# A one-core vision block: reordered ScalarE, VectorE and GpSimd queues around the first norm, the group gate and the start of the expert loop

## The chip, the cores and the metric

The kernel runs on one core of one Trainium2 chip. The metric is device time in microseconds of one launch; times compared below are medians. The engines are called as in the profile: PE (TensorE), ACT (ScalarE), DVE (VectorE), POOL (GpSimd), SP (the queue that issues most DMAs). Each engine executes its own queue in order; they meet only through semaphores.

## The reference, cut to what matters

64 images give 16 patches each, 1024 tokens of width 192. After the embedding comes an attention layer over the 16 tokens of an image, then a mixture of experts with the two best of eight:

```python
h = layernorm(tokens(x)) @ W + b                        # 3840 -> 192
x = layernorm(h)
q, k, v = split(x @ W_qkv + b_qkv)
gw = softmax(gelu(v @ W_gp))                            # 49 groups
group_weight = gw @ gw.T
s = softmax((q @ k.T) * scale * group_weight)
h = h + (((1 - a) * s + a * group_weight) @ v) @ W_proj + b_proj
x = layernorm(h)
probs = softmax(x @ gate_w + gate_b)                    # 8 experts, top 2, renormalised
y = sum over the 2 of comb[e] * (gelu(x @ w1[e] + b1[e]) @ w2[e] + b2[e])
feats = clip(green_diag(clip(x @ v_w + v_b)))           # a recurrence over the 16 places
h = h + y + bk_scale * (feats @ out_w + out_b)
```

## The kernel before, in words

The tokens are held as 8 tiles of 128, in two halves (`f` = 0 and 1) of 4 tiles; most stages handle half 0 and then half 1. Products that must keep fp32 precision are made from a high part (rounded to a short type by a Copy) and a low part (the difference): `high_rows` and `high_w1` on ACT make high parts, `low_rows` and `low_x` on DVE, `low_parts` and `low_of_pair` on POOL the low ones. `low_of_pair` is an accumulating DMA that POOL issues.

The order of each queue is written out by hand. The places that matter here, in order of time:

- **First norm.** DVE makes `h` of a half and its statistics (`norm`, L897), ACT takes the square root (`deviation`, L588), DVE the reciprocal, and both write normalised rows (`norm_rows` on ACT, L592). PE transposes them (`turn_rows`, L1315) and ACT and DVE cut them into high and low parts (`high_rows` L620, `low_rows` L918). Between these ACT works through `high_w1` (L597): 16 Copies of 128x768 that turn expert weights into high parts, in the order of `HIGHS`, with no hurry. The weights of experts 6 and 7 (pair 3) are loaded at the start; those of pairs 0 and 1 are issued by SP after `t_sum` (the end of the embedding), those of pair 2 after `pe_vg` 2.
- **Projections and groups.** For each half PE makes three blocks of q and k in banks `b0`, `b1`, `b5` (L1339 to L1349; the first two are "the two large projections") and then values and group logits (L1376 to L1380, `pe_vg`). Before the change ACT copies `b0` and `b1` out (`take_q` L651, `take_k` L655); DVE copies `b5` (`low_heads` L929). The group gate goes ACT Gelu (L661), DVE less-max (L937, L938), ACT Exp (L666), DVE shares (L944 to L946), PE transposes (`turn_groups`, L1387). ACT loads a table at each change between Gelu and Exp. PE's second half waits for `b0` and `b1` to be copied out.
- **POOL in that stretch:** `low_parts` of the mixed weights (L366), two `low_of_pair`, two additions of 64x768 for the experts 6 and 7 (L408), two additions of 128x768 into `hb` (L414), and a further `low_of_pair`.
- **Routing.** DVE ranks the tokens, makes tables and combination weights (until L1134); POOL runs links 0 to 9 of the 16-link recurrence (`grow_chain`, three instructions each, L453 to L456; `ON_POOL` = 10) and then issues the gather of the rows of block 0 (L476); DVE takes the links from 10 on with two instructions each (L1142, L1143).
- **Start of the expert loop.** A block is 128 gathered tokens of one expert. PE: `turn_x` (transposes, L1502), `up` twice (L1514 to L1524, where L1523 and L1524 wait for DVE's `low_x` of the block, `v_xl`), `turn_h` (L1529), `down` (L1536, waits for DVE's `take_h`, `v_hgT`). ACT: `high_x` (L755) and `gelu` (L764). DVE runs `low_x(0)`, the last links, `low_x(1)`, `features` (12 small instructions, L1149 to L1162), reads a loop bound (`value_load`, L1208) and only then comes to `take_h(0)` (L1183). From there PE works block after block; results are scattered by POOL (L496).

PE runs matmuls of no use (`idle_work`, L1259) where it would otherwise stand still.

## Time and profile before

| what | us |
|---|---|
| median of 3 runs | 223.41 |
| lowest, highest | 222.92, 227.79 |
| the profiled execution | 223.47 |
| its span, first to last instruction | 221.4 |
| PE, DVE, ACT, POOL busy | 196.4, 132.6, 99.8, 99.7 |

The profiled execution is one launch under the hardware profiler; its 223.47 us are 2.1 us more than the span, which lie around the instructions. All positions below are microseconds from the start of the span. A timeline row gives start, duration, engine, line, operation, output<-input with shapes, a count where neighbours were merged, and in brackets the idle time of the engine before it and what ended that.

### The profile page before, as it was taken

How to read it: one execution, taken by the hardware profiler on the slowest of the kernel's cores; microseconds unless marked ns; L12 is line 12 of the kernel's file. 1: busy time of each engine (PE TensorE's matmuls, PEld its weight loads, DVE VectorE, ACT ScalarE, POOL GpSimd, SP SyncE). 2: the span in 40 equal slices, each digit the busy share in tenths (PEclk: the TensorE clock that was granted, in tenths of full speed). 3: DMA queues.
4: the chain of work that ended last, by engine and by line, in shares of the span. 5: the costliest groups of instructions: out<-in, count | busy, mean ns of one | idle time of the engine just before them, and what ended most of it. 6: DMA issues, size and time to landing. Idle time of an engine off the chain costs nothing.

```text
span 221.4 us, 4119 instructions
## 1 busy us (share of the span) xinstructions
PE 196.4 (89%) x1182; PEld 171.6 (77%) x1183; DVE 132.6 (60%) x426; ACT 99.8 (45%) x232; POOL 99.7 (45%) x121
## 2 busy tenths in 40 slices
PE   8899999859999987878787999999999999999830
PEld 8899997338887866733556899999999999999720
DVE  3699997876568887578652743444544444444500
ACT  0645371888998664232461143333433334433300
POOL 5000017549904704187625045566547646553340
PEclk9999999988999999587999999999999999999995
DMA  6999992998789599999210323223121432242100
GB/s 203 306 333 415 306 214 30 284 266 157 141 107 251 99 120 97 335 317 412 91 37 22 107 41 49 44 39 53 39 39 20 53 55 36 37 52 32 18 6 4
DMA packets 14023, 29.15 MB, mean 132 GB/s; under 512 B 2802, under 2 KB 6864, under 8 KB 14009
## 3 DMA queue, kind: packets, MB, share of 16 engines
q1 hardware_dynamic: 8248, 20.16, 29.1%
q0 software_dynamic: 5472, 8.02, 25.2%
q10 hardware_dynamic: 288, 0.79, 0.9%
q8 instruction: 9, 0.15, 0.3%
q14 instruction: 6, 0.04, 0.1%
HBM read 21.42 MB, written 3.54 MB: 113 GB/s over the span
## 4 chain that ended last, share of the span: by engine, by line
PE 48%; DVE 22%; ACT 11%; issue 5%; POOL 5%; DMA 5%; DVEq 0%; SPq 0%; POOLq 0%; ACTq 0%
PE psE L1536 17%; PE psT L1529 5%; DVE early L822 4%; DVE early L816 3%; PE psT L1514 3%; PE psT L1523 3%; PE psT L1520 3%; PE psT L1524 3%; PE psT L1517 3%; DVE early L830 3%; POOL qk L454 2%; DMA attn<-in_mult_w_dram 2%; DVE bn L899 2%; DMA xg<-hn_rows,gid 1%; PE bank L1559 1%
## 5 line engine op out<-in xcount | busy, mean ns | idle before, releaser
L1536 PE MATMUL psE<-attn,qk 128*128 x240 | 43.3, 330 | 2.8 <-DVE qk L1183 2.8
L1536 PEld LDWEIGHTS psE<-attn,qk 128*128 128x128 f32 x240 | 38.5, 190 | 4.1 <-issue 3.3
L764 ACT ACTIVATE qk<-psT 128x384 f32<-128x384 f32 x40 | 19.2, 480 | 45.6 <-PE psT L1529 45.6
L1183 DVE COPY qk<-psT 128x384 f32<-128x384 f32 x40 | 20.4, 553 | 13.1 <-PE psT L1529 12.4
L1282 PE MATMUL psT<-early,X 128*128 128x193 f32 (+1 forms) x128 | 22.2, 327 | 0.0
L1282 PEld LDWEIGHTS psT<-early,X 128*128 128x128 f32 (+1 forms) x128 | 21.1, 190 | 0.0
L1514 PE MATMUL psT<-w1p,xan 128*128 x40 | 17.6, 441 | 0.6 <-ACT xbb L756 0.4
L1167 DVE SCALAR_TENSOR_TENSOR xal<-bank,xan 128x128 fp32r<-128x128 f32 x21 | 6.1, 291 | 17.9 <-ACT xbb L756 17.0
L496 POOL DMA_INDIRECT out_dram<-g_sb,cur x7 | 11.1, 1581 | 11.9 <-DMA out_dram<-bw_sb,cur 3.9
L1529 PE MATMUL psT<-cst,qk 128*128 128x128 f32 x120 | 16.4, 273 | 0.0
L496 POOL DMA_INDIRECT out_dram<-bw_sb,cur x7 | 11.0, 1578 | 11.1 <-DMA out_dram<-g_sb,cur 8.0
L755 ACT ACTIVATE xan<-bank 128x128 fp32r<-128x128 f32 x21 | 5.8, 277 | 21.1 <-PE bank L1503 21.1
L1529 PEld LDWEIGHTS psT<-cst,qk 128*128 128x128 f32 x120 | 14.2, 140 | 0.9 <-issue 0.2
L366 POOL TENSOR_TENSOR qal<-attn,qah 128x384 fp32r<-128x384 f32 x1 | 1.5, 1470 | 28.5 <-ACT qbl L577 28.5
L1517 PE MATMUL psT<-w1p,xah 128*128 x40 | 13.7, 342 | 0.1
L1520 PE MATMUL psT<-w1p,xbh 66*128 x40 | 13.6, 340 | 0.0
L1523 PE MATMUL psT<-w1p,xal 128*128 x40 | 13.6, 340 | 0.0
L1524 PE MATMUL psT<-w1p,xbb 128*128 x40 | 13.4, 336 | 0.0
L476 POOL DMA_INDIRECT xg<-hn_rows,cur x11 | 10.9, 992 | 5.5 <-issue 2.6
L1259 PE MATMUL psT<-offb 128*128 128x512 bf16 x42 | 12.7, 453 | 0.8 <-issue 0.8
L604 ACT ACTIVATE w1p<-w1p 128x768 fp32r<-128x768 f32 x16 | 12.8, 832 | 0.5 <-ACT hn L594 0.5
L476 POOL DMA_INDIRECT xg<-hn_rows,gid x10 | 10.0, 1000 | 6.2 <-PE bank L1503 2.9
(347 smaller groups left out, 453.9 us busy)
## 6 DMA issues: line engine op xcount, KB each, us to landing
attn<-in_w_dram SPq DMA_DIRECT2D x8, 576.0 KB, 14.2
X<-in_pixels_dram SPq DMA_DIRECT2D x6, 512.0 KB, 11.3
w1p<-in_w_dram SPq DMA_DIRECT2D x4, 768.0 KB, 8.6
w1p<-in_w_dram SPq DMA_DIRECT2D x8, 384.0 KB, 9.1
w1p<-w1p POOLq DMA_DIRECT2D x4, 768.0 KB, 8.1
attn<-in_mult_w_dram SPq DMA_DIRECT2D x6, 480.0 KB, 10.6
w1p<-w1p POOLq DMA_DIRECT2D x3, 384.0 KB, 10.0
X<-in_pixels_dram SPq DMA_DIRECT2D x2, 384.0 KB, 8.0
```

The costliest lines, as they stand in the source:

```text
L476: pool.indirect_dma_start(rows[:, :], None, hn2_rows, bass.IndirectOffsetOnAxis(index, 0)).then_inc(landed, 16)
L496: pool.indirect_dma_start(out, bass.IndirectOffsetOnAxis(index, 0), rows[:, :], None, bounds_check=last_row, oob_is_err=False, compute_op= ...
L764: act.activation(hg.rearrange("p (c n) -> p c n", c=FC)[:, :, rows], (b0, b1)[part][:, 0:FH].rearrange("p (n c) -> p c n", c=FC), ACT.Gelu ...
L1183: dve.tensor_copy(hT[:, 3 * part:3 * part + 3, :].rearrange("p c n -> p (c n)"), (b2k, b3)[part][:, 0:FH]).then_inc(S["v_hgT"], 1)
L1282: pe.matmul(tview[:, t // 2, t % 2, 0:D + 1], X[0:k, c, tok(t)], weff[0:k, c, :], start=(i == 0 and t % 2 == 0), stop=(i == CHUNKS - 1), s ...
L1514: pe.matmul(dst, xan[:, :], piece(AH), start=True, stop=False)
L1517: pe.matmul(dst, xah[:, :], piece(AL), start=False, stop=False)
L1520: pe.matmul(dst, xbh[0:HI + 2, :], piece(BL, HI + 2), start=False, stop=False)
L1523: pe.matmul(dst, xal[:, :], piece(AH), start=False, stop=False)
L1524: pe.matmul(dst, xbb[:, :], piece(BH), start=False, stop=True).then_inc(S[f"pe_up{part}"], 1)
L1529: mm = pe.transpose((b2k, b3)[part][:, (c % 3) * P:(c % 3 + 1) * P], hg[:, c * P:(c + 1) * P], ident)
L1536: mm = pe.matmul(b4[:, 0:D], hT[:, c, :], w2s[:, bass.ds(e * FC + c, 1), :], start=(c == 0), stop=(c == FC - 1))
```

## The change

- ACT: `deviation(0)` and the first `norm_rows` stand directly behind `mixed_weights`, with `high_w1` 2 and 3 behind them; the counts of `high_w1` between the later steps are 1, 2 and 3 (before: 2 ahead, then 1, 1 and 2).
- DVE instead of ACT copies q and k of each half out of `b0` and `b1`; the semaphore `a_q` becomes `v_q`.
- POOL issues `low_of_pair(3)` ahead of `low_parts`, and `low_of_pair(0)` behind the additions of the experts 6 and 7.
- POOL runs 9 links of the recurrence, DVE one more.
- ACT runs one Gelu on a 128x1 tile behind the routing work, so that the table of the loop's Gelu is loaded there.
- DVE reads the loop bound ahead of `low_x(0)`, and runs `features` ahead of `low_x(1)`.

```diff
@@ -37,7 +37,7 @@
-ON_POOL, AT_FIRST = 10, 6
+ON_POOL, AT_FIRST = 9, 6
@@ -396,11 +396,10 @@  (gpsimd)
+            low_of_pair(3, AL, P)
             pool.wait_ge(S["v_hnb"], 1)
             low_parts(wga[:, :], wgb[:, :], gah[:, 0:VG], gal[:, 0:VG], gbb[:, 0:VG], gbl[:, 0:VG], "a_g1", "p_g1")
-            low_of_pair(3, AL, P)
-            low_of_pair(0, AL, P)
             pool.wait_ge(S["v_hnb"], 2)
             for e in THIN_POOL:
...
+            low_of_pair(0, AL, P)
             pool.wait_ge(S["s_bpr"], 16)
@@ -629,17 +629,16 @@  (scalar)
             high_w1(0, 2)
             mixed_weights()
-            high_w1(2, 4)
             deviation(0, 2)
             act.wait_ge(S["v_nmr"], 1)
             norm_rows(h, 0)
-            high_w1(4, 5)
+            high_w1(2, 3)
             high_rows(0, b7)
             deviation(1, 3)
-            high_w1(5, 6)
+            high_w1(3, 5)
             act.wait_ge(S["v_nmr"], 2)
             norm_rows(h, 1)
-            high_w1(6, 8)
+            high_w1(5, 8)
@@ -647,14 +646,6 @@  (scalar)
-            def take_q(f):
-                act.wait_ge(S["pe_qk"], 3 * f + 1)
-                act.activation(q0[:, cols[f]], b0, ACT.Copy).then_inc(S["a_q"], 1)
-
-            def take_k(f):
-                act.wait_ge(S["pe_qk"], 3 * f + 2)
-                act.activation(k0[:, cols[f]], b1, ACT.Copy).then_inc(S["a_q"], 1)
@@ -683,16 +674,12 @@  (scalar)
-            take_q(0)
-            take_k(0)
             high_rows(1, b4)
             group_gelu(0)
             take_values(0)
-            take_q(1)
             act.wait_ge(S["s_alpha"], 16)
             act.activation(sig[:, 1:2], sig[:, 0:1], ACT.Exp, scale=-1.0).then_inc(S["a_sig"], 1)
             group_exp(0)
-            take_k(1)
             group_gelu(1)
@@ -747,6 +734,7 @@  (scalar)
+            act.activation(warm[:, :], cst[:, C_ONE:C_ONE + 1], ACT.Gelu_apprx_tanh)
             act.wait_ge(S["v_emap"], 1)
@@ -946,10 +934,22 @@  (vector)
+            def take_q(f):
+                dve.wait_ge(S["pe_qk"], 3 * f + 1)
+                dve.tensor_copy(q0[:, cols[f]], b0).then_inc(S["v_q"], 1)
+
+            def take_k(f):
+                dve.wait_ge(S["pe_qk"], 3 * f + 2)
+                dve.tensor_copy(k0[:, cols[f]], b1).then_inc(S["v_q"], 1)
+
+            take_q(0)
+            take_k(0)
             low_heads(0)
             low_rows(1, b4)
             groups_less_max(0)
+            take_q(1)
             group_shares(0)
+            take_k(1)
             low_heads(1)
@@ -1201,11 +1201,12 @@  (vector)
             grow_chain(ON_POOL, 13)
+            middle = dve.value_load(nblk[0:1, 3:4], min_val=TOP * TOKENS // P // 2 - 4, max_val=EVEN // 2 - 4)
+
             low_x(0)
             grow_chain(13, PLACES)
+            features()
             low_x(1)
-            features()
-            middle = dve.value_load(nblk[0:1, 3:4], min_val=TOP * TOKENS // P // 2 - 4, max_val=EVEN // 2 - 4)
@@ -1355,7 +1356,7 @@  (tensor)
-                            pe.wait_ge(S["a_q"], i + 1)
+                            pe.wait_ge(S["v_q"], i + 1)
@@ -1382,13 +1383,13 @@  (tensor)
-                pe.wait_ge(S["a_q"], f + 3)
+                pe.wait_ge(S["v_q"], f + 3)
...
-                pe.wait_ge(S["a_q"], 2 * f + 2)
+                pe.wait_ge(S["v_q"], 2 * f + 2)
```

## Rows read from the trace of the kernel before

**Rows 1.** Part 4 of the page, the chain that ended last, shares by engine

```profile
PE 48%; DVE 22%; ACT 11%; issue 5%; POOL 5%; DMA 5%; DVEq 0%; SPq 0%; POOLq 0%; ACTq 0%
```

**Rows 2.** Timeline of ACT, 34 to 56 us: start, us, engine line, operation, tiles, idle before

```profile
43.67 1.58 ACT L604 ACTIVATE w1p<-w1p 128x768 fp32r<-128x768 f32 x2
...
52.34 1.56 ACT L604 ACTIVATE w1p<-w1p 128x768 fp32r<-128x768 f32 x2
...
54.77 0.59 ACT L623 ACTIVATE tah<-psE 128x512 fp32r<-128x512 f32 x1
```

**Rows 3.** Timeline of DVE, 34 to 56 us, same columns

```profile
53.59 0.68 DVE L931 COPY qk<-bank 64x512 f32<-64x512 f32 x1 [1.35 <-PE bank L1349]
...
55.86 0.69 DVE L921 TENSOR_TENSOR tal<-psE,tah 128x512 fp32r<-128x512 f32 x1 [0.88 <-ACT tbb L625]
```

**Rows 4.** Timeline of PE, 55 to 110 us

```profile
57.30 0.50 PE L1348 MATMUL psT<-tal,qah 128*128 128x512 f32 x1
...
62.48 0.60 PE L1387 MATMUL psT<-cst,attn 128*49 128x128 f32 x4
```

**Rows 5.** Timeline of ACT, 55 to 110 us

```profile
56.51 1.28 ACT L661 ACT_TABLE_LOAD   x1
...
65.72 0.37 ACT L666 ACTIVATE attn<-attn 128x196 f32<-128x196 f32 x1
```

**Rows 6.** Timeline of DVE, 55 to 110 us

```profile
58.56 1.24 DVE L938 TENSOR_TENSOR attn<-attn,gred 128x196 f32<-128x196 f32 x1
61.13 0.36 DVE L944 TENSOR_REDUCE gred<-attn 128x4 f32<-128x196 f32 x1 [1.33 <-ACT attn L666]
...
64.40 0.36 DVE L938 TENSOR_TENSOR attn<-attn,gred 128x196 f32<-128x196 f32 x1
...
67.11 0.69 DVE L968 TENSOR_TENSOR attn<-bank,cst 128x512 f32<-128x512 f32 x1
```

**Rows 7.** Timeline of POOL, 30 to 135 us

```profile
52.33 3.65 POOL L408 TENSOR_TENSOR w1p<-w1p 64x768 f32<-64x768 f32 x2 [0.17 <-DVE hn L914]
55.95 3.63 POOL L414 TENSOR_TENSOR hb<-attn,bpr 128x768 f32<-128x768 f32 x2
...
103.00 0.21 POOL L453 TENSOR_TENSOR qk<-qk 128x10 f32<-128x10 f32 x1
...
104.62 1.11 POOL L476 DMA_INDIRECT xg<-hn_rows,gid  x1 [0.64 <-POOL qk L456]
```

**Rows 8.** Timeline of PE, 106 to 142 us

```profile
107.95 0.33 PE L1502 MATMUL bank<-cst,xg 128*128 128x128 f32 x1 [0.54 <-DMA xg<-hn_rows,gid]
...
113.43 0.34 PE L1523 MATMUL psT<-w1p,xal 128*128 x1
...
115.44 0.27 PE L1503 MATMUL bank<-cst,xg 128*64 128x128 f32 x1
117.46 2.21 PE L1536 MATMUL psE<-attn,qk 128*128 x12 [1.75 <-DVE qk L1183]
```

**Rows 9.** Timeline of DVE, 106 to 142 us

```profile
106.39 0.26 DVE L1142 TENSOR_TENSOR qk<-qk 128x9 f32<-128x9 f32 x1
...
108.98 0.29 DVE L1167 SCALAR_TENSOR_TENSOR xal<-bank,xan 128x128 fp32r<-128x128 f32 x1 [1.14 <-ACT xbb L756]
...
112.59 0.29 DVE L1167 SCALAR_TENSOR_TENSOR xal<-bank,xan 128x128 fp32r<-128x128 f32 x1 [1.66 <-ACT xbb L756]
...
116.28 1.02 DVE L1183 COPY qk<-psT 128x384 f32<-128x384 f32 x2 [0.77 <-issue]
```

**Rows 10.** Timeline of ACT, 106 to 142 us

```profile
108.43 0.28 ACT L755 ACTIVATE xan<-bank 128x128 fp32r<-128x128 f32 x1 [7.43 <-PE bank L1503]
...
110.37 1.28 ACT L764 ACT_TABLE_LOAD   x1
```

**Rows 11.** DMAs issued at 37.1 to 38.5 us on tile w1p: issue to landing

```profile
DMA to landing us min/median/max: 5.0/7.4/8.7
```

**Rows 12.** Table by stretch, 89 to 92 us: PE busy (x instructions), PEclk, DMA share, GB/s

```profile
89.00:92.00 3.00, 2.48 (x12) 0.50 1.01 356
```

More of the change, by code:

```diff
@@ L270, in tower @@
         names = """s_cst s_gb s_tokb s_qkv s_wp s_bpr s_alpha s_gate s_sw d_b1 d_bias s_w2 s_bk v_weff a_sq
-            v_chain v_one v_acc t_sum t_beta a_w v_h p_hb pe_hT a_hT pe_qk a_q v_qk pe_vg a_vp a_gelu v_gsub
+            v_chain v_one v_acc t_sum t_beta a_w v_h p_hb pe_hT a_hT pe_qk v_q v_qk pe_vg a_vp a_gelu v_gsub
             a_gexp v_gw pe_gwT a_gwT pe_wvT a_wvT pe_wg a_wg pe_gw v_csub a_cexp v_A pe_AT a_AT pe_o d_hn2
```

## Prediction

> **What bounds the kernel now.** I read the chain that ended last first: PE holds 48% of it, DVE 22%, ACT 11% [rows 1], so no single engine sets the time. The kernel goes from stages in which a small instruction on one engine releases one on the next, to an expert loop in which PE stands without a gap. The change touches only the first kind, so its worth is by how much earlier the loop starts; the loop and the last scatters then move as one piece. After the shares I read the timelines of each engine in three stretches (first norm and groups, gathers, loop start) for what ended each idle time.
>
> *First norm and projections (43 to 57 us).* ACT sets the pace. Two weight Copies stand ahead of the first deviation, 1.58 us together [rows 2], and DVE's reciprocal waits for it. After the second norm ACT runs two weight Copies at 52.34, then the two Copies of q and k, and reaches the high rows only at 54.77 [rows 2]. DVE's low rows wait for these (0.88 us idle at 55.86, [rows 3]), and PE's last products of q and k of half 1 wait for the low rows until 57.30; from there PE runs on to the group transposes at 62.48 [rows 4].
>
> *Group gate (57 to 67).* ACT again, mostly by tables: the load at 56.51 is 1.28 us, and three more follow before the last Exp at 65.72 [rows 5]. DVE follows with the shares and the masked products at 67.11 [rows 6]; it then has the attention to itself, without long waits.
>
> *Loop start (103 to 118).* PE stands 0.54 us for the first gather [rows 8], which POOL issues at 104.62, behind the last link of its recurrence [rows 7]. Then the first `down` starts at 117.46 after 1.75 us idle, released by DVE's `take_h(0)` [rows 8]; that was late because `features` and the loop bound (0.77 us of issue) stood ahead of it [rows 9].
>
> **The change part by part.** The sum is made against the profiled execution: 223.47 us, span 221.4, which is 0.06 above the median of the runs.
>
> *1. Deviation ahead of the weight Copies.* What goes from the path is the two Copies: they take 1.58 as a pair and overlap their neighbour by 0.1 [rows 2], so 1.5 us. The deviation then starts at 43.7 as the high parts end. What is late next: DVE's variance, which was there before the high parts ended, so nothing. Everything behind (norm rows, transposes, statistics of half 1) moves by 1.5. The one Copy that stays between norm and high rows takes 0.8 as before, and the two (before: one) ahead of the second norm rows end at about 49.9, as the reciprocal's result comes at 50.0: they fit, with 0.1 to spare. Three Copies follow instead of two, 3 x 0.78 = 2.35 us.
>
> *2. Copies of q and k.* ACT loses two, so high rows of half 1 start at 52.34 - 1.5 + 2.35 = 53.2 instead of 54.77: 1.6 us earlier. On DVE a Copy out of a bank took 0.68 us for 64x512 [rows 3] and the 128x512 subtraction from a bank 0.69 [rows 3]; I take 0.65 for one of a queue, between nothing saved by overlap and 0.1. The first two fall into 1.35 us in which DVE waited for PE; since the first block is ready 0.9 before the third, they push `low_heads` by about 0.4, which the 0.88 us of idle behind it swallows [rows 3]. If that cover were gone, 0.4 us would be added ahead of the low rows. So low rows and PE's last products move from 57.30 to 55.7, and PE's run to the group transposes ends at 60.9 instead of 62.48 [rows 4]. The second pair of copies is in step 4.
>
> *3. POOL.* The DMA issue ahead of `low_parts` fills 1.4 us in which POOL waited for DVE, and costs nothing. The two 64x768 additions start 1.5 earlier, at 50.85, and take 3.65; then comes the other DMA issue, about 1.5 with its gap, so that `hb` is added from about 56.0 to 59.7, where it was before (55.95, 3.63 us, [rows 7]).
>
> *4. Group gate.* The subtraction L938 of half 0 took 1.24 us at 58.56, the same one of half 1 0.36 [rows 6]; the long one ended at 59.80, 0.2 behind the end of POOL's second `hb` addition (55.95 + 3.63 = 59.58, [rows 7]). So it was held by POOL. It now comes up earlier: high rows end at 54.9, table 1.28, Gelu 0.34, maximum 0.4 give 57.0, which is inside the *first* of POOL's two additions (to 57.85). Bounds: it is let in between the two and ends at 58.1, or it waits for both and ends at 59.9. I take the first, since the one case shown ended with the instruction it had met; the second is a rival. The Trainium skill (SBUF — State Buffer, "Who interferes with whom") says the same for one pair: whoever came second is blocked until the other's instruction has finished. By it the wait is the first addition alone; the 0.2 us between POOL's end and L938's agrees, and of two in a row no run here tells.
>
> Then ACT: values at 57.2, Exp table (no q Copy ahead of it) to 58.5, Exp 58.6 to 59.0. DVE: `take_q(1)` falls before that, shares end at 60.0, `take_k(1)`, `low_heads(1)`, the small ones, and 62.4 for the maximum of half 1. ACT: Gelu table to 60.2, Gelu waits for PE until 60.95 (before: it stood behind the table), values, transposed groups to 62.5, table to 63.8, last Exp at 63.8 instead of 65.72 [rows 5]. PE's scores are 1.5 earlier and not late. So DVE's masked products come at 65.2 instead of 67.11 [rows 6]: **1.9 us gained**. From there to the routing each engine has the same queue as before, with DVE foremost, and the weights, DMAs and `hb` have moved by 1.5 or more; the 1.9 stays.
>
> *5. Links.* In the frame of before (all 1.9 earlier in truth) POOL would now reach the gather at 103.00 + 0.64 instead of 104.62 [rows 7], 1.0 earlier. PE is free of its idle work 0.54 ahead of the rows [rows 8]: so the first transposes gain 0.5, no more. DVE has one link more, about 0.5.
>
> *6. DVE around `low_x`.* In this stretch DVE sets the end. From 106.39 to `take_h(0)` at 116.28 are 9.89 us, of which 1.14 and 1.66 were waits for ACT [rows 9]; 7.1 are work. Now ACT is earlier in both places (the rows land earlier; the table is gone), the waits vanish, and with the added link there are 7.6 us of work up to the end of `low_x(1)`: 114.0. PE's L1523 of block 1, which was at 113.43 and waited for nothing, is now the late one, at 114.0. From L1523 to the end of `turn_x` PE had 115.44 + 0.11 - 113.43 = 2.1 us [rows 8], and `down` can follow at once, since `take_h(0)` is two copies (1.02, [rows 9]) under it. `down(0)` starts at 116.15 instead of 117.46: **1.3 us gained**. The loop bound keeps its 0.77, now ahead of `low_x(0)`; it would take back 0.2 there, inside this sum.
>
> *7. Early Gelu table.* It costs 1.3 + 0.2 us on ACT, hidden in 7.43 us of idle [rows 10], and takes 1.28 from the first Gelu (110.37, [rows 10]). Alone it gives at most 0.4 at PE's first product of block 1; with step 6 DVE is later there, so nothing is added to the sum. What it hides is in step 6: without it `low_x(1)` would meet the same end.
>
> Sum: 223.47 - 1.9 - 1.3 = 220.3, less 0.06 for the median: **220.2**.
>
> **The rivals.**
> *A. L938 waits for both additions.* For: POOL's two follow without a gap [rows 7]. Against: the held one ended within 0.25 of its meeting partner. L938 then ends at 59.9, Exp follows at once, and the 1.33 us that DVE had waited at 61.13 [rows 6] is filled by the two copies, so that L938 of half 1 ends at 64.8 as before (64.40 + 0.36, [rows 6]). The last Exp starts at 64.85: 0.9 gained instead of 1.9. Time 221.2.
> *B. The clock in the gate stage.* From 89 to 92 us the granted clock was 0.50, which is 1.2 GHz of 2.4, with PE busy 2.48 of 3.00 us [rows 12] on the gate's small products, after a stretch of short ones with gaps. If the fall meets later work, about half of the 2.48 is saved, 1.2 us: 219.0. If it comes as much earlier, transposes and products of the half before cost as much more: 221.4. The change shifts this stage by 1.9 against whatever sets the fall, so either can be.
> *C. Slower: the weights of pair 0.* The change puts three weight Copies between norm rows and high rows, and the second of them, at 51.65, needs the two loads issued at 37.34 to 38.6. These took at most 8.7 us [rows 11], landing by 47.3. But the accumulating DMA of pair 3 is now issued at 43.8 and shares the queues with them. Each microsecond past 51.65 is a microsecond on ACT's path; the kernel is slower than before from a landing at 54.9 on. At twice the 8.7 it is 56.0: 4.35 lost against 3.2 gained, 224.6. Against it: most of the load has moved before 43.8.
>
> **How the numbers follow.** Forecast 0.50, with its own range 219.6 to 220.9; A 0.24; B 0.09 for 219.0 and 0.12 for 221.4; C 0.05. The range must hold 8 in 10: it goes down to B's 219.0 and up to A together with B's loss, 221.2 + 1.2 = 222.4, which leaves out C and what lies past 219.0. Two per cent of 223.41 is 4.5 us, about what a measurement of this kernel can tell from no change: below 218.9 I see 0.07 (B's gain on a full step 4), above 227.9 0.01, within 0.92.
>
> **What would show it.** ACT's first deviation within 0.1 us of the last high part; PE's L1348 of half 1 near 55.7; L938 of half 0 ending near 58.1 (A: near 59.9); the last Exp of the groups near 63.8; masked products near 65.2; at the loop start no idle before `down(0)` and a short wait of L1523 of block 1 for `low_x(1)`; from there a loop as long as before. It is wrong if `down(0)` is not about 3.2 us earlier (117.46 to 114.3), if the loop has grown, or if ACT stands waiting for a weight load near 51.7.

## The result, and the profile after

The changed kernel takes 223.26 us (median of 20 runs, 222.29 to 226.38) where the kernel before, on the same chip, takes 226.12 (20 runs, 222.92 to 231.25). The ratio is 0.9947, with a 95% interval of 0.9922 to 0.9973: 1.2 us faster, between 0.6 and 1.8. The forecast was 3.2, and the median lies above the range of 219.0 to 222.4. Executions of one kernel fall into a faster and a slower kind, the slower with a lower mean granted TensorE clock (of the kernel before, 223.4 us at 0.953 and 228.4 at 0.927), so each ratio here compares the faster kind alone and isn't the quotient of the medians, which go over all runs. The profiled execution took 222.66 us, its span is 220.6. Below I compare intervals between marked instructions and not positions. The embedding alone ended 0.54 us earlier in this execution than in the one before (the matmuls of `t_sum` start at 34.49 instead of 35.04), which the change does not touch.

The page's part 4, the chain that ended last, by engine; [rows 1] is the same line of before. Under it the same part by line, of before and then of after:

```profile
PE 57%; DVE 17%; DMA 10%; ACT 5%; issue 3%; SPq 3%; POOL 1%; DVEq 0%; POOLq 0%; ACTq 0%
...
PE psE L1536 17%; PE psT L1529 5%; DVE early L822 4%; DVE early L816 3%; PE psT L1514 3%; PE psT L1523 3%; PE psT L1520 3%; PE psT L1524 3%; PE psT L1517 3%; DVE early L830 3%; POOL qk L454 2%; DMA attn<-in_mult_w_dram 2%; DVE bn L899 2%; DMA xg<-hn_rows,gid 1%; PE bank L1559 1%
...
PE psE L1537 17%; DMA attn<-in_mult_w_dram 6%; PE psT L1530 6%; PE psT L1515 4%; PE psT L1518 3%; PE psT L1524 3%; PE psT L1521 3%; PE psT L1525 3%; DMA xg<-hn_rows,gid 2%; SPq L296 1%; DMA out_dram<-g_sb,cur 1%; PE bank L1560 1%; DVE attn L926 1%; PE bank L1503 1%; DVE early L810 1%
```

DMA has gone from 5% to 10% and POOL from 5% to 1%. Most of the DMA's rise isn't of the change: the load of the embedding's weights (`in_mult_w_dram`), which the change does not touch, has gone from 2% to 6%, because the chain of this execution runs through one such load from 8.29 to 22.42 us, where that of before ran through DVE. At the loop start the chain goes through the gather's transfer (2%, before 1%) and no longer through POOL's links (L454 held 2%). That is a first hint, and the timelines must say the rest.

Timeline of ACT, 42 to 74 us (start, duration, engine, line, operation, tiles, idle before), against [rows 2, 5]:

```profile
43.12 0.21 ACT L590 ACTIVATE sd<-var 128x4 f32<-128x4 f32 x1
43.83 0.98 ACT L594 ACTIVATE hn<-attn,nmr,rstd 128x192 f32<-128x192 f32 x2 [0.50 <-DVEq L900]
...
50.35 2.30 ACT L604 ACTIVATE w1p<-w1p 128x768 fp32r<-128x768 f32 x3
52.56 0.57 ACT L623 ACTIVATE tah<-psE 128x512 fp32r<-128x512 f32 x1
...
59.09 0.37 ACT L657 ACTIVATE attn<-attn 128x196 f32<-128x196 f32 x1 [0.95 <-DVE attn L926]
...
63.82 0.37 ACT L657 ACTIVATE attn<-attn 128x196 f32<-128x196 f32 x1 [0.25 <-DVE attn L926]
...
72.62 1.58 ACT L604 ACTIVATE w1p<-w1p 128x768 fp32r<-128x768 f32 x2 [0.82 <-DMA w1p<-in_w_dram]
```

The deviation (L590) stands directly behind the high parts. The Exp of the first half (59.09) and of the second (63.82) both wait for DVE's L926, which is L938 of before; and at 72.62 ACT waits 0.82 us for the weights of pair 2, where before no such wait stood.

Timeline of DVE, 42 to 118 us, against [rows 3, 6, 9]:

```profile
50.11 0.68 DVE L939 COPY qk<-psT 128x512 f32<-128x512 f32 x1
50.71 0.68 DVE L943 COPY qk<-psT 128x512 f32<-128x512 f32 x1
...
53.65 0.69 DVE L909 TENSOR_TENSOR tal<-psE,tah 128x512 fp32r<-128x512 f32 x1 [0.96 <-ACT tbb L625]
...
56.35 2.71 DVE L926 TENSOR_TENSOR attn<-attn,gred 128x196 f32<-128x196 f32 x1
...
109.37 0.29 DVE L1167 SCALAR_TENSOR_TENSOR xal<-bank,xan 128x128 fp32r<-128x128 f32 x1 [2.15 <-ACT xbb L744]
...
115.45 1.02 DVE L1183 COPY qk<-psT 128x384 f32<-128x384 f32 x2 [1.22 <-PE psT L1530]
```

The first two copies fit in front of the low rows (0.96 us of idle stand behind them). L926 is recorded as 2.71 us instead of 1.24. Late in the list DVE waits where it used to be waited for.

POOL, 40 to 76 us, and its gather, against [rows 7]:

```profile
53.91 1.24 POOL L380 DMA_DIRECT2D w1p<-w1p  x1
54.71 4.12 POOL L414 TENSOR_TENSOR hb<-attn,bpr 128x768 f32<-128x768 f32 x2
59.12 0.98 POOL L380 DMA_DIRECT2D w1p<-w1p  x1 [0.30 <-POOL hb L414]
...
73.12 3.23 POOL L380 DMA_DIRECT2D w1p<-w1p  x3 [5.04 <-DMA w1p<-in_w_dram]
...
102.75 1.11 POOL L476 DMA_INDIRECT xg<-hn_rows,gid  x1 [0.94 <-DVE gid L1099]
```

The row at 73.12 is POOL's first DMA issue behind the landing of pair 2's weights. The same row of the kernel before:

```profile
72.84 2.23 POOL L380 DMA_DIRECT2D w1p<-w1p  x2 [2.86 <-DMA w1p<-in_w_dram]
```

PE at the loop start, against [rows 8]:

```profile
108.18 0.48 PE L1503 MATMUL bank<-cst,xg 128*128 128x128 f32 x1 [0.72 <-DMA xg<-hn_rows,gid]
...
112.77 0.27 PE L1503 MATMUL bank<-cst,xg 128*128 128x128 f32 x1
...
116.68 1.51 PE L1537 MATMUL psE<-attn,qk 128*128 x8
```

The gather is issued 1.87 us earlier (102.75 against 104.62), yet the first transpose of its rows stands at 108.18, 0.23 later than before (0.78 later if both are counted from `t_sum`: 73.69 and 72.91). The 1.75 us of idle in front of the first `down` are gone. The table by stretch says what the rows waited for (PE, PEld, DVE, ACT, POOL busy with instructions, then PEclk, DMA share, GB/s):

```profile
102.00:104.00 2.00, 2.00 (x5) 0.46 (x3) 1.79 (x13) 0.00 (x0) 1.11 (x1) 0.50 1.04 426
104.00:106.00 2.00, 0.99 (x4) 0.32 (x4) 1.64 (x10) 0.00 (x0) 1.60 (x5) 0.50 0.96 393
106.00:108.00 2.00, 1.45 (x4) 0.27 (x2) 1.04 (x6) 0.00 (x0) 0.41 (x2) 0.50 0.45 172
108.00:110.00 2.00, 1.82 (x9) 1.22 (x10) 0.59 (x3) 1.07 (x5) 0.24 (x1) 0.50 0.02 9
```

The transfer engines are full until 106. What fills them are the loads that SP issues for the down weights (`w2`, 4.6 MB), behind the weights of pair 2 and the accumulating transfers. And the clock stands at 0.50 (1.2 GHz) in these eight microseconds, where before it was 0.87 from 105.5 to 106 and 1.00 from there on.

Where does this full stretch begin? With POOL's issue behind pair 2. From that issue to the first transpose of the rows it is 35.11 us before (72.84 to 107.95) and 35.06 after (73.12 to 108.18). Counted from `t_sum`, the issue itself came 0.83 us later than before (38.63 against 37.80), and so did the rows, by 0.78. So the late weights of pair 2 delay not only ACT but also the start of all transfers that lie ahead of the gather.

The accounts, each mark counted from `t_sum` and before minus after: norm rows 1.46 gained; last Exp of the gate 1.35; first L1015 (the first sum into `hb`) 0.69; `gid` 0.42; first `down` 0.23; end of span 0.25 (from the first `down` to the end it is 103.9 us in both). So the first 1.46 came, and then it was lost in three places: 0.1 in the gate, 0.66 at the weights of pair 2, and 0.5 between there and the first `down`, where the DVE order should have won 1.3. (Of this 0.5, 0.27 lies between the first L1015 and `gid`, a stretch that takes 25.4 to 26.6 us over the runs below; what moves it was not examined.)

### The profile page after: what moved, and what is told of

Read it like the earlier page. It is cut to its first block, busy times and chain, and to the rows that moved or that the text cites. A ratio compares the mean times of both kernels' runs of the same rounds, so it can differ in the third digit from the quotient of the medians.

```text
span 220.6 us, 4116 instructions
## 1 busy us (share of the span) xinstructions
PE 198.9 (90%) x1182; PEld 172.9 (78%) x1183; DVE 136.5 (62%) x432; ACT 98.4 (45%) x229; POOL 98.7 (45%) x118
## 4 chain that ended last, share of the span: by engine, by line
PE 57%; DVE 17%; DMA 10%; ACT 5%; issue 3%; SPq 3%; POOL 1%; DVEq 0%; POOLq 0%; ACTq 0%
PE psE L1537 17%; DMA attn<-in_mult_w_dram 6%; PE psT L1530 6%; PE psT L1515 4%; PE psT L1518 3%; PE psT L1524 3%; PE psT L1521 3%; PE psT L1525 3%; DMA xg<-hn_rows,gid 2%; SPq L296 1%; DMA out_dram<-g_sb,cur 1%; PE bank L1560 1%; DVE attn L926 1%; PE bank L1503 1%; DVE early L810 1%
## 5 line engine op out<-in xcount | busy, mean ns | idle before, releaser
L1537 PEld LDWEIGHTS psE<-attn,qk 128*128 128x128 f32 x240 | 38.5, 190 | 2.1 <-issue 1.3
L1260 PE MATMUL psT<-offb 128*128 128x512 bf16 x42 | 13.6, 479 | 1.0 <-issue 1.0
L476 POOL DMA_INDIRECT xg<-hn_rows,gid x10 | 10.0, 996 | 10.1 <-PE bank L1504 3.3
```

The lines of the kernel that those rows point to most:

```text
L476: pool.indirect_dma_start(rows[:, :], None, hn2_rows, bass.IndirectOffsetOnAxis(index, 0)).then_inc(landed, 16)
L1537: mm = pe.matmul(b4[:, 0:D], hT[:, c, :], w2s[:, bass.ds(e * FC + c, 1), :], start=(c == 0), stop=(c == FC - 1))
```

## Experiments

One table holds the intervals of all runs but no_residual_add, each from that run's profile: A, norm rows of half 0 on ACT to the last Exp of the gate; B, from there to the first L1015, with ACT's wait for pair 2 in it; C, `gid` to the first transpose of block 0, with PE's wait for the rows; D, `gid` to the first `down`.

| run | A | B | wait, pair 2 | C | wait, rows | D |
|---|---|---|---|---|---|---|
| before | 19.88 | 11.50 | 0 | 5.32 | 0.54 | 14.83 |
| changed | 19.99 | 12.16 | 0.82 | 6.52 | 0.72 | 15.02 |
| changed_again | 19.98 | 13.06 | 1.66 | 6.54 | 1.79 | 16.09 |
| front_part_alone | 19.99 | 12.51 | 0.83 | 7.19 | 2.44 | 18.36 |
| exp_before_copies | 19.99 | 11.70 | 0 | 6.47 | 1.74 | 16.03 |
| pool_order_back | 19.80 | 11.57 | 0 | 5.69 | 0.96 | 14.11 |
| hold_w2 | 19.96 | 12.13 | 0.92 | 4.57 | 0 | 13.56 |
| hold_and_order | 19.81 | 11.49 | 0 | 5.09 | 0 | 13.49 |
| no_early_table | 19.81 | 11.94 | 0.26 | 4.58 | 0 | 13.56 |
| copies_on_act | 20.61 | 12.58 | 1.38 | 4.68 | 0 | 13.57 |
| hold_order_exp | 19.79 | 11.47 | 0 | 5.09 | 0.32 | 13.58 |
| end_part_alone | 19.90 | 15.62 | 0 | 5.12 | 0 | 13.52 |
| hold_w2_on_before | 19.89 | 15.63 | 0 | 4.92 | 0 | 14.99 |

The two 15.6 fell into a stretch with a granted clock of 0.50 (68 to 78 us) and are not used. In these two executions attention ended some 4 us late, so the transfers had more time to drain than in the others: their C, and what the rows contribute to their D, is not proof either.

A begins behind a stretch that also moves: from `t_sum` to the norm rows it is 9.32 to 9.34 us in eight executions of versions with the new order of ACT, and 11.21 to 11.45 in the three (hold_w2, pool_order_back, no_early_table) whose granted clock fell to 0.50 between 38 and 46 us; of the old order it is 10.80 twice, and 12.68 with such a fall (hold_w2_on_before). The fall costs more than the change wins there, and no interval of the table contains it.

From POOL's issue behind pair 2 to the rows it takes 35.06 to 35.44 us in the kernel before, the changed one, changed_again, exp_before_copies and pool_order_back, and 35.5 to 35.8 in no_residual_add and front_part_alone; with held loads and the new front it takes 32.77 to 34.23 (five runs). So where nothing is held, this stretch and not the issue of the gather places its rows.

**hold_w2.** The changed kernel, with the last two of the eight `w2` loads (1.15 MB) held on SP until the rows of the first gather are there.

```diff
             for e in range(E):
+                if e == E - 2:
+                    sp.wait_ge(S["d_xg0"], 16)
```

> The changed kernel, with one wait more on SP: the loads of w2 for experts 6 and 7 (1.15 MB of 4.6) are issued only when the rows of block 0 have landed. Theory D (drain): in the changed kernel the gather of block 0 was issued at 102.75 and its rows were used at 108.18, because the transfer engines were full until about 106. Then here the share falls to near nothing by about 102.5, the rows are there at 105.5 to 106.5, and the first down starts 1.5 to 2 us earlier than in the changed kernel; time 221.3 to 221.9. Rival P (PE's low clock): PE ran at 0.50 from 102 to 110 and this is what made the loop late, not the rows. Then the rows land early, but the loop starts less than 0.7 us earlier; time 222.6 or more.

Ratio 0.988 (0.978 to 0.998, 6 runs, median 223.83). The same table by stretch:

```profile
104.00:106.00 2.00, 1.32 (x7) 0.39 (x4) 1.83 (x14) 0.00 (x0) 1.04 (x2) 1.00 0.67 277
106.00:108.00 2.00, 0.44 (x3) 0.21 (x4) 1.62 (x10) 0.00 (x0) 1.60 (x4) 1.00 0.25 86
108.00:110.00 2.00, 2.00 (x16) 1.35 (x14) 1.42 (x7) 0.91 (x5) 0.77 (x5) 1.00 0.68 162
```

The transfer engines run nearly empty (share 0.25) before the rows are wanted and fill again behind them; C falls from 6.5 to 4.57, the wait is gone, the clock stays at 1.00, and D is 13.56 instead of 15.02: 1.46 us, where rival P allowed less than 0.7. That the late rows do not come from the clock is seen in changed_again below, where it stood at 1.00 from 100 to 108 us and C was the same. (Six runs make a wide interval, and their median, 223.83, isn't below that of the changed kernel; the gain is read from C and D.)

**end_part_alone** and **front_part_alone.** The change cut in two. The first is the kernel before with `ON_POOL` = 9, the early Gelu table, and DVE's new order around `low_x`; the second is the changed kernel with exactly these undone.

```diff
-ON_POOL, AT_FIRST = 10, 6
+ON_POOL, AT_FIRST = 9, 6
...
+            act.activation(warm[:, :], cst[:, C_ONE:C_ONE + 1], ACT.Gelu_apprx_tanh)
...
+            middle = dve.value_load(nblk[0:1, 3:4], min_val=TOP * TOKENS // P // 2 - 4, max_val=EVEN // 2 - 4)
+
             low_x(0)
             grow_chain(13, PLACES)
-            low_x(1)
             features()
-            middle = dve.value_load(nblk[0:1, 3:4], min_val=TOP * TOKENS // P // 2 - 4, max_val=EVEN // 2 - 4)
+            low_x(1)
```

> The kernel before with only the parts at the loop start: 9 links on POOL, the early Gelu table, the loop bound ahead of low_x(0), features ahead of low_x(1). Theory D: the gather is issued 1 us earlier, but the rows land when the transfers have drained, as before (108); the first down starts about 1.3 us earlier, since this part of the gain needs no earlier rows. Time 1.0 to 1.5 under the kernel before. Rival F: the gain is in the front part; then this one is within 0.4 of the kernel before.

> The changed kernel with the parts at the loop start put back: the order of ACT and POOL at the first norm and q, k copied by DVE stay. Theory D: what the front wins (1.4 us at the last Exp of the groups, 0.5 to 0.7 at the end of attention) is taken back at the drain of the transfers ahead of the first gather, so this kernel is within 0.5 us of the kernel before. Rival F: it is 0.7 to 1.4 us faster.

The end part alone gives 0.9937 (0.9894 to 0.998, 13 runs), as much as the whole change; the front part alone 1.0058 (1.000 to 1.0117, 12 runs), so its 1.4 us bring nothing and rather cost something: 1.3 us by the middle of that interval, where at most 0.5 either way was expected. In the end part D is 13.52, 1.3 us less than before. That no wait for the rows stands there proves little, since attention was late in this execution; what is of the DVE order is the stretch from the rows to `down`, 8.40 us instead of 9.51. In the front part the rows come 2.44 us after PE is ready for them. Both have `A` as before: the front's gain is all in front of the norm rows.

**pool_order_back.** The changed kernel with both DMA issues of POOL where they were.

```diff
-            low_of_pair(3, AL, P)
             pool.wait_ge(S["v_hnb"], 1)
             low_parts(wga[:, :], wgb[:, :], gah[:, 0:VG], gal[:, 0:VG], gbb[:, 0:VG], gbl[:, 0:VG], "a_g1", "p_g1")
+            low_of_pair(3, AL, P)
+            low_of_pair(0, AL, P)
...
-            low_of_pair(0, AL, P)
             pool.wait_ge(S["s_bpr"], 16)
```

> The changed kernel with POOL's two low_of_pair in the order of before (both behind low_parts, ahead of the 64x768 additions). Theory D: the transfers have no hole at 52 to 56 us (share 0.18 at 54 to 56 in the changed kernel), so the weights of pair 2 land about 1 us earlier and ACT's 0.82 us wait for them at 72.6 goes; in exchange POOL's hb additions end about 1 us later and hold DVE's L926 as much longer (3.5 us instead of 2.7). Attention ends within 0.5 us of the changed kernel, the transfers drain 0.5 to 1 us earlier; time 0.3 to 1 us less. Rival: the later L926 costs its full 0.9 us and the time is 0.5 to 0.9 us more.

Ratio 0.9861 (0.9798 to 0.9924, 8 runs, median 221.71). The wait for pair 2 is gone, B is 11.57, though the clock stood at 0.50 to 0.87 from 72 to 78 us; in hold_w2, with the wait and 1.00 throughout, B is 12.13. So the clock does not make this difference. C is 5.69 with 0.96 of wait: the rows are still late, for the loads are not held. And DVE's L926 is let in between POOL's two additions:

```profile
59.90 2.08 DVE L926 TENSOR_TENSOR attn<-attn,gred 128x196 f32<-128x196 f32 x1
```

The first addition started at 59.93 and took 1.83, so it ended 0.22 before L926 did; I had expected L926 to be held for 3.5 us. The time is 1.9 us less than that of the changed kernel by the two ratios (0.3 to 1 expected). So step 3 of the prediction, "costs nothing", was wrong: with POOL's new order the transfers met such that 0.6 to 0.7 us were lost at the weights of pair 2. Whether the order itself does it is asked again under copies_on_act.

**exp_before_copies.** The changed kernel with the second score Exp ahead of the two weight Copies that wait for pair 2.

```diff
-            high_w1(12, 14)
             score_exp(1)
             act.activation(warm[:, :], cst[:, C_ONE:C_ONE + 1], ACT.Sqrt)
+            high_w1(12, 14)
```

> The changed kernel with ACT's Exp of the scores of half 1 (and the Sqrt table) ahead of the two weight Copies that waited 0.82 us for the weights of pair 2. Theory W: that wait is 0.7 us of the attention's length; from the last Exp of the groups to DVE's first addition of the output (L1015) it takes 11.5 us as in the kernel before, not 12.2. But the gather's rows still wait for the drain of the transfers, so the loop starts no earlier in step: time within 0.5 us of the changed kernel. Rival: the 0.7 us show in full at the loop's start.

B falls from 12.16 to 11.70, without a wait, so the late weights had cost that much through the Exp behind them. C is 6.47 all the same, with a wait of 1.74. The time: 0.9925 (0.9883 to 0.9968, 12 runs), not to be told from the changed kernel.

**no_residual_add.** The changed kernel without POOL's two additions into `hb`, which is set to zero at the start instead. The residual is left out, the routing differs and the loop has 22 blocks instead of 20 (264 `down` matmuls, 12 a block, against 240), so only the front is read.

```diff
+            for f in range(2):
+                pool.memset(hb[:, half[f], :], 0.0).then_inc(S["p_hb"], 1)
+                pool.wait_ge(S["p_hb"], f + 1)
...
-            for f in range(2):
-                pool.tensor_tensor(hb[:, half[f], :], h[:, half[f], :],
-                                   bpr[:, :].unsqueeze(1).broadcast_to([P, HALF, D]),
-                                   ALU.add).then_inc(S["p_hb"], 1)
```

> The changed kernel without POOL's two additions of h and the bias into hb (hb is zeroed at the start instead, so the residual of the attention is left out). Theory L: DVE's L926 of half 0 was held by these: it takes 0.36 us instead of 2.71, the first Exp of the groups starts 0.5 to 1.0 us earlier, and from the norm rows to the last Exp it takes 19.0 to 19.4 us instead of 20.0. The DMA of pair 0's low parts and the one behind it are issued up to 3.6 us earlier too, so ACT's wait for pair 2 shrinks or goes. Rival: L926 is slow by itself or is held by the DMA issue; then it stays above 1 us.

ACT's timeline, 58 to 64 us:

```profile
58.24 0.35 ACT L656 ACTIVATE attn<-attn 128x196 f32<-128x196 f32 x1
58.61 1.28 ACT L651 ACT_TABLE_LOAD   x1
60.62 0.33 ACT L651 ACTIVATE attn<-psT 128x196 f32<-128x196 f32 x1 [0.73 <-PE psT L1380]
...
63.44 0.37 ACT L656 ACTIVATE attn<-attn 128x196 f32<-128x196 f32 x1
```

L926 is 0.36 us long, the first Exp waits for nothing, and the interval A is 63.44 - 44.04 = 19.40. That is 0.6 less than in the changed kernel and 0.5 less than before. It is not more because PE comes next: the Gelu of the second half waits 0.73 us for PE's group products. The two additions therefore cost the changed kernel 0.6 us in the gate. The second expectation failed: ACT still waited 0.87 us for pair 2, although POOL issued its transfers of pair 0 and of the 384 KB behind it at 54.1 and 54.9. They ran one behind the other, and at 60.62, when SP issued the loads, the 384 KB were still moving (92 to 98 GB/s from 61 to 63.5 us).

**hold_w2_on_before.** The kernel before with the held loads.

> The kernel before with the wait of hold_w2 (the loads of w2 for experts 6 and 7 behind the landing of block 0's rows). Theory D: before the change the gather was issued only at 104.62, by POOL's links, and landed 3.3 us later, when the transfers were nearly drained; so the hold brings 0 to 0.4 us here, against 1.5 in the changed kernel. Rival: the hold helps both alike, 1.5 us.

Ratio 0.9998 (0.992 to 1.0075, 13 runs). The rows are on time (C 4.92, in an execution with late attention), and it helps nothing, because DVE's `features` still stand in front of `take_h(0)`:

```profile
122.27 1.02 DVE L1185 COPY qk<-psT 128x384 f32<-128x384 f32 x2 [0.77 <-issue]
```

This is [rows 9] again, and D is 14.99. So hold and DVE order need each other: the hold gives nothing in the old order (14.83 and 14.99), 1.46 in the new one (15.02 and 13.56).

**hold_and_order.** The changed kernel with both mended: the `w2` loads held, POOL's order as before.

> The changed kernel with both: the hold of w2's last two loads, and POOL's low_of_pair in the order of before. Theory D: the gains add up in part: no wait of ACT for pair 2, rows landed within 3.5 us of the gather's issue, from the index gid to the first down 13.5 us instead of 15.0. Time 219.5 to 220.8, some 3 us under the kernel before, which is what the prediction gave for the change. Rival P: without the drain something else (the clock of PE, low_x) sets the same start, and the time is above 221.3.

Ratio 0.9858 (0.9797 to 0.9918, 12 runs, 220.11 to 225.1), which is 3.2 us under the kernel before, as expected; the median of all runs, 222.82, is above the 219.5 to 220.8. The interval lies just below the first one of the changed kernel (0.9922 to 0.9973), but overlaps that of changed_again (0.9896 to 0.9992), and pool_order_back alone had 0.9861. So the times do not show that the hold adds anything to POOL's old order; only the intervals do (D 13.49 against 14.11). B 11.49, C 5.09, D 13.49, no wait for either transfer. Counted from `t_sum`, the first `down` comes at 80.24 (115.87 - 35.63); before it was 82.42, after 82.19.

no_early_table, copies_on_act and hold_order_exp are made from this version.

**no_early_table.** Without the Gelu on the small tile.

```diff
-            act.activation(warm[:, :], cst[:, C_ONE:C_ONE + 1], ACT.Gelu_apprx_tanh)
```

> The version with the held down weights and POOL's old order, without the early load of the Gelu table. Theory (as step 7 of the prediction): the table that ACT then loads on demand stands in the time in which ACT waits for the up products of block 0, so gid to the first down matmul stays at 13.5 us (to 13.9), and the time stays with that of the version it is made from (222.8 median, 220.1 at its best). Rival: with the rows landing early again ACT has no slack there, and the load of 1.28 us shows in full: 14.8 us, and a time 1.3 us higher.

D is 13.56 (13.49 in hold_and_order), the median 222.64 (4 runs) against 222.82. The table is loaded on demand in the wait for the up products:

```profile
111.06 1.28 ACT L753 ACT_TABLE_LOAD   x1
112.36 0.49 ACT L753 ACTIVATE qk<-psT 128x384 f32<-128x384 f32 x1
113.07 0.28 ACT L744 ACTIVATE xan<-bank 128x128 fp32r<-128x128 f32 x1 [0.22 <-PE bank L1505]
```

Behind it ACT still waits 0.22 us for PE. Step 7 holds: the early table is worth nothing, and its price of 1.5 us is hidden as well.

**copies_on_act.** With the four copies of q and k back on ACT, where they stood.

> The version with the held down weights and POOL's old order, with the q and k copies back on ACT. Theory: what holds the gate is POOL's first residual addition (through L926's line) and then PE's scores of the second half, not ACT's copies, so from the norm rows to the last Exp of the gate it stays at 19.4 to 20.2 us (19.81 with the copies on DVE), and the time within 0.5 us. Rival, the prediction's reading of step 4: ACT's four copies (2.3 us) stand on the gate's path once the deviation is early, and the last Exp comes 1 us or more later: 20.8 us or above.

A is 20.61: between the two theories, 0.8 us above the 19.81 with the copies on DVE. ACT's timeline, 52 to 65 us:

```profile
52.53 0.57 ACT L654 ACTIVATE qk<-psT 128x512 f32<-128x512 f32 x1
53.01 0.58 ACT L658 ACTIVATE qk<-psT 128x512 f32<-128x512 f32 x1
53.49 0.59 ACT L625 ACTIVATE tah<-psE 128x512 fp32r<-128x512 f32 x1
...
59.47 0.35 ACT L667 ACTIVATE attn<-attn 128x196 f32<-128x196 f32 x1
...
64.44 0.37 ACT L667 ACTIVATE attn<-attn 128x196 f32<-128x196 f32 x1
```

No wait stands before either Exp or the Gelu between them, so with the copies ACT is the bound by itself; without them it is not, and POOL and PE take its place 0.8 us further down. My theory, that the copies were worth at most 0.4, fell. This also explains why A stays at 19.9 from before to after. The early deviation puts three weight Copies between the norm rows and the high rows instead of two (2.30 us instead of 1.56, +0.74: before, from 45.84 to 54.77, 8.93; here, from 43.83 to 53.49, 9.66). The copies of q and k on DVE give that back, and no more.

A second finding: here POOL's order is the old one, and still ACT waited 1.38 us for pair 2. So it isn't the order as such. The weights' own rows, from eight runs: when POOL issued its accumulating transfer behind the additions, when SP issued the loads of pair 2, and what the first (768 KB) took.

| run | POOL | SP | SP's load | ACT waits |
|---|---|---|---|---|
| before | 59.88 | 62.67 | 6.6 | 0 |
| changed | 59.12 | 60.44 | 10.1 | 0.82 |
| changed_again | 59.43 | 60.77 | 10.7 | 1.66 |
| hold_w2 | 61.43 | 62.75 | 9.8 | 0.92 |
| copies_on_act | 60.38 | 61.37 | 9.3 | 1.38 |
| pool_order_back | 63.98 | 63.97 | 4.9 | 0 |
| hold_and_order | 61.55 | 61.53 | 5.0 | 0 |
| hold_order_exp | 60.60 | 60.61 | 4.9 | 0 |

The accumulating transfer of 384 KB took 6.3 to 6.4 us where it was issued first. Loads issued 1.0 to 1.3 us behind it came late; 2.8 behind, nearly half of it was over; issued at the same moment, the load went first and POOL's took 8.2 to 9.9. The two meet so narrowly because POOL's issue hangs on the end of the additions and SP's on PE's group products. no_early_table (both at 62.7, 7.9 us, a wait of 0.26) fits only half, and in no_residual_add the load came late (9.5 us) although POOL had issued 5.7 us ahead. What the runs share is that a plain load is late where accumulating bytes are still to move ahead of it, whatever put them there. No run changed this distance alone, so it is a reading of the rows and not a proof.

**changed_again.** The changed kernel once more, unaltered.

> The changed kernel itself, unaltered, for a second profile. Theory of the full transfer queues: again the pair-2 weights are waited for (0.8 us), the first gather's rows are waited for behind DMA (0.5 us or more) at 5 us or more after gid, whatever the clock does; norm rows to last Exp 20.0 us, gid to the first down matmul 14.7 us or more. If instead the late rows of the first profile were one execution's chance, gid to down comes out at 13.5 us as in the version that holds the down weights. Median 222 to 225 us.

Ratio 0.9944 (0.9896 to 0.9992, 10 runs, median 224.07): the result stands. A is 19.98, the wait for pair 2 is there (1.66), and so are the late rows:

```profile
109.55 0.47 PE L1503 MATMUL bank<-cst,xg 128*128 128x128 f32 x1 [1.79 <-DMA xg<-hn_rows,gid]
```

C agrees to 0.02 us (6.54 and 6.52), which is what a transfer that waits for others to drain should show; D is 16.09 because the stretch from the rows to `down` took 9.55 instead of 8.50: the granted clock was 0.50 from 110 to 114, where in the first profile it was back at 1.00 from 112 on.

**hold_order_exp.** hold_and_order with the edit of exp_before_copies.

> The version with the held down weights and POOL's old order, and the second score Exp moved ahead of the two pair-1 weight copies (L604, 14th and before). Theory: what this Exp waits for is ready by then, so the stretch from the gate's last Exp to the first L1015 falls from 11.5 to about 11.0 us (it was 11.70 against 12.16 in the changed kernel with this edit alone), and, as the rows are no longer held by the transfers, the gain of 0.5 us reaches the end: best runs about 219.6. Rival: the weight copies that are then later hold PE's pair-1 matmuls instead, and nothing or less than nothing is left: 220.1 or above at best.

B is 11.47 against 11.49: the 0.5 us that I expected did not come. With the weights on time there is nothing for the Exp to step past; what it had won in exp_before_copies was that wait. The best version by its four runs (221.09 median, 220.34 to 223.76, ratio 0.9805 with 0.9641 to 0.9968), but not to be told from hold_and_order.

## Why the prediction was wrong

The sum had two terms. The 1.9 us of the front measured 1.35 at the last Exp, 0.69 at the first L1015 and 0.42 at `gid`; the 1.3 us of the loop start measured 0.2 lost (D 15.02 against 14.83). Both failed in steps that counted engines and took transfers as free: "costs nothing" in step 3 and "the 1.9 stays" in step 4.

- **Step 1, right.** Deviation right behind the high parts (43.12), norm rows 1.46 us earlier against `t_sum` (forecast 1.5), reciprocal ready in time for the second norm rows.
- **Step 2, right in its parts.** The DVE copies took 0.68 each, gap behind them 0.96, and PE's L1349 of half 1 came at 55.09, which is 55.6 in the frame of before (forecast 55.7).
- **Step 3, wrong: "costs nothing".** Its other sentence, that POOL's additions into `hb` stay at their place, held (58.83 is 59.38 in the frame of before, forecast 59.7). I followed POOL's instructions and not its transfers. The accumulating transfers moved against SP's loads of pair 2, which moved too (60.44 instead of 62.67, since PE was early). The load took 10.1 us instead of 6.6. The last of pair 2, which releases POOL's next issue, landed later than before (POOL's L380 at 38.63 and 37.80 from `t_sum`), and ACT stood for it: 0.66 us lost (B 12.16 against 11.50).
- **Step 4, wrong in the choice that it named.** I let L938 in between POOL's two additions, to end at 58.1. It was held through both, ended at 59.06, 0.23 us behind POOL's end (58.83), and the first Exp waited 0.95 for it; in the frame of before that end is 59.6. This is rival A's place. The last Exp gained 1.35 and not 1.9 (rival A gave 0.9). The sum without a hold was sound: with the additions gone A is 0.5 less than before, forecast 0.4, and PE's group products come next, as the text had it. The Trainium skill (SBUF — State Buffer, "Who interferes with whom"), which the step weighs, holds that whoever issues first has the shared pair for the whole instruction and the other is blocked. The traces agree where L926 met the second addition alone (the kernel before, end_part_alone, hold_w2_on_before): it ended 0.2 us behind it each time. For two in a row both ways were seen, below.
- **"From there ... the 1.9 stays", wrong.** I followed the engines' queues from 67 to 103 us and not the transfer queue, which is full from 76 to 106 (share 0.83 or more in every two microseconds). Whatever is won ahead of it on the engines, the first gather's rows land when it has drained, some 35.1 us behind POOL's issue for pair 2, and that issue came 0.83 us later. [Rows 12] had the DMA share of 1.01 in it, and I read only the clock.
- **Step 5, right in its size, and without effect.** POOL's gather follows `gid` after 1.09 us instead of 1.99 (0.9 earlier, forecast 1.0). The rows did not come earlier. Where the queue is free C is 0.23 (hold_and_order) to 0.75 (hold_w2) below before, forecast 0.5.
- **Step 6, right where the rows are on time.** D is 13.49 to 13.58 in all six such runs with DVE's new order, against 14.83: 1.3 us, as forecast. In the changed kernel itself D is 15.02, so this term of the sum, 1.3 gained, measured 0.2 lost: "the rows land earlier" was its condition, and they landed later.
- **Step 7, right.** no_early_table.
- **Rival C** did not come at pair 0, whose weights were there; its mechanism (weights that share the queues with POOL's accumulating transfer) came at pair 2. **Rival B**: in the gate stage the clock was 0.50 as before, and no difference is read there.

With both transfers mended, the first `down` comes 2.2 us before that of before (80.24 against 82.42) in hold_and_order and 2.8 in hold_order_exp (79.60). (The two differ mostly in the stretch from the first L1015 to `gid`, 26.12 and 25.43 us.) The 3.2 was thus reachable nearly whole: the engines' part of the sum lacked 0.55 in step 4, and most of the rest was lost in transfers that I had taken for free.

## What to carry to other kernels

Before a gain ahead of a transfer is counted, look at the DMA share of the stretch between: where it is 1.0, that queue sets the time, and the gain ends at its landing. Loads that nobody needs soon should be held behind the one that is on the path; here a wait on the first gather's semaphore took 1.5 us from the stretch between `gid` and the first `down`, but only together with the engine order that could use it. Look also for what starts the full stretch: here it was the landing of one load, and a delay of 0.8 us there came back 35 us later. And a DMA issue that is moved has two costs: the issuing engine's time, and the place that its bytes take among the others'.

## What the runs showed of the hardware

- **Accumulating transfers fill the engines with few bytes.** Of the changed kernel, 78 to 84 us, the queue table of the DMA view (packets, MB, share of 16 engines):

```profile
q0 software_dynamic: 257, 0.69, 102.7%
```

  That is 0.69 MB in 6 us at full share, 117 GB/s; the plain loads at 102 to 104 moved 426 GB/s at the same share. It depends on the transfer: the one of 768 KB moved 195 GB/s (56 to 59 us, share 1.09), the one of 384 KB 98 (60.5 to 63.5, share 1.01). By estimate 384 KB in this mode cost as much of the queue as 1.7 MB of plain loads (384 x 426 / 98).
- **Two GpSimd instructions in a row and a DVE one.** In the changed kernel and all runs with its POOL order, L926 arrived 1.64 us into the first addition, 0.2 ahead of the second, and was held to the end of both (2.69 to 2.71 us, five profiles). There the additions follow a DMA issue and are recorded as 2.31 to 2.32 us each, the second starting 1.8 behind the first, so their records overlap. With the 64x768 additions ahead of them the first is recorded as 1.83 to 1.85 and the second as 1.95 to 1.97, and L926 got in between: 2.08 to 2.10 us in four profiles, where it started with the first addition, and 1.11 in copies_on_act, where it arrived 0.95 into it. What decides between the two is open; no run separated it from the time of arrival.
- **A late landing and the clock.** In five profiles with late rows (changed, changed_again, front_part_alone, exp_before_copies, pool_order_back) the granted clock was 0.50 for two microseconds or more between 108 and 114 us. In four of them it fell behind the stretch in which PE had little to do (0.45 us busy of 2.00 at 108 to 110 in changed_again); in the changed kernel's it had stood at 0.50 since 102. In the kernel before, with 0.54 us of wait, it stayed at 1.00. With the rows on time it stayed at 1.00 in hold_w2 and no_early_table, but it was 0.50 to 0.60 in a part of the stretch in hold_and_order, copies_on_act and end_part_alone too, so the wait is not the only cause. The price by rows: the eight small matmuls of L1547 took 1.92 us in the changed kernel and 1.04 at 1.00 in hold_w2.
